# An input also laid out channels first, a projection centred once, and its scale applied to the result

## What was changed

The host also hands over `x_t`, the input with channels first. It is loaded by DMA straight into `xu`, the stationary operand of the projection. The transposes of the input, their copies on ScalarE, and the product of ones with the bias go. The gain is multiplied into the projection's weights as before, and once, in the start, the mean over the 512 features is taken out of the weights. The rows are still loaded, now in halves of 256 features and for mean and variance alone; one power gives the inverse deviations of all three tiles. VectorE scales the product, adds the bias (`token_sum`) and applies the ReLU (`token_relu`) into one of two buffers `h0`, which replaces ScalarE's ReLU and its copy from `h0n` to `h0`. Steps of the ahead work move; in the start, 16 small powers become one; the weights of the projection are loaded ahead of the input. The core of the diff:

```diff
-AT_X, AT_TOK, AT_T1 = (13, 24, 35), (23, 27, 37), (32, 40, 46)
-AT_BC, AT_DELTA, AT_U = 47, (48, 49), (51, 53)
-AT_ABS, AT_EXP, AT_LN = 50, 51, 52
-AT_OUT, AT_T2, AT_GATE = (59, 60), (67, 68), 70
+AT_TOK, AT_T1 = (22, 27, 32), (33, 38, 43)
+AT_BC, AT_DELTA, AT_U = 45, (47, 48), (50, 52)
+AT_ABS, AT_EXP, AT_LN = 49, 50, 51
+AT_OUT, AT_T2, AT_GATE = (59, 60), (67, 69), 71
 TURN = 72
-AT_GEXP, AT_WT, AT_B2 = 73, 78, (80, 82)
-AT_GATES, AT_INIT, AT_H0 = 79, 84, 21
+AT_GEXP, AT_WT, AT_B2 = 75, 79, (81, 83)
+AT_GATES, AT_INIT = 80, 84
...
-X_STATS, H_STATS = (2, 9, 16), (14, 18, 22)
-X_ROWS, H_ROWS = (6, 12, 19), (17, 21, 25)
-X_POWER, H_POWER = (8, 20, 32), (29, 35, 42)
-X2_ROWS, X2_LOW, GATE_SUM, GATE_ROWS = 0, 2, 3, 5
+X_HALVES, X_VAR, X_POWER = (0, 2, 4, 6, 8, 10), 11, 22
+TOK_SUM, H_STATS, H_ROWS = (12, 15, 18), (13, 16, 19), (16, 19, 22)
+H_POWER = (28, 33, 38)
+X2_ROWS, X2_LOW, GATE_SUM, GATE_ROWS = 0, 2, 4, 6
 X2_POWER = 64
-LOAD_1, LOAD_2, LOAD_NEXT, STORE = 9, 15, 22, 10
-AHEAD = set(AT_X + AT_TOK + AT_T1 + AT_U + AT_DELTA) | {AT_BC}
+LOAD_X, LOAD_T, STORE = (2, 4, 6, 8, 10, 12), (1, 15, 18), 10
...
+        h0 = [sb(f"h0{n}", [P, NT, D]) for n in range(2)]
+        tokb_r = sb("tokb_r", [P, D])
...
+            def load_x(b, k):
+                sp.wait_ge(S["x_step"], 9 * b - 3 + 3 * (k // RF) + k % RF)
+                sp.dma_start(x_tok[:, :], x_v[b, k // RF, :, (k % RF) * D:(k % RF) * D + D]).then_inc(S["x_in"], 16)
+            def load_turned(b, j):
+                if j == 0:
+                    sp.wait_ge(S["tap_done"], KC * DH * b)
+                else:
+                    sp.wait_ge(S["tok_psum"], NT * b + j)
+                sp.dma_start(xT0_s, x_t[b, j]).then_inc(S["xT_in"], 16)
...
+                    for j in range(NT):
+                        if ahead and n == LOAD_T[j]:
+                            load_turned(b + 1, j)
+                    for k in range(NT * RF):
+                        if ahead and k < NT * RF - 1 and n == LOAD_X[k]:
+                            load_x(b + 1, k + 1)
+                        if ahead > 1 and k == NT * RF - 1 and n == LOAD_X[k]:
+                            load_x(b + 2, 0)
...
+                if n == N_TOK // 16:
+                    for j in range(NT):
+                        sp.dma_start(first_rows[j], x_v[0, j]).then_inc(S["x_in"], 16)
+                    for j in range(NT):
+                        sp.dma_start(place(0, j)[0], x_t[0, j]).then_inc(S["xT_in"], 16)
...
-            def turn_x(b, j, s=0):
-                pe.wait_ge(S["xhat0_ready"], NT * b + j + 1)
-                x_rows, _, bank = place(b, j, s)
+            def tokens(b, j):
+                turned, bank = place(b, j)
+                pe.wait_ge(S["xT_in"], 16 * NT if isinstance(b, int) and b == 0 else 16 * (NT * b + j + 1))
                 for k in range(FK):
-                    last = nc.tensor.transpose(bank[:, k * P:(k + 1) * P], x_rows[:, k * 128:(k + 1) * 128],
-                                               ident[0:P, 0:P])
-                last.then_inc(S["xT0_psum"], 1)
-            def tokens(b, j, s=0):
-                _, turned, bank = place(b, j, s)
-                pe.wait_ge(S["xT0_ready"], NT * b + j + 1)
-                mm(bank[0:P, 0:D], one.broadcast_to([1, P]), tokb_s, start=True, stop=False)
-                for k in range(FK):
-                    last = mm(bank[0:P, 0:D], turned[:, k * P:(k + 1) * P], tokw_s[:, k, :], start=False,
+                    last = mm(bank[0:P, 0:D], turned[:, k * P:(k + 1) * P], tokw_s[:, k, :], start=(k == 0),
                               stop=(k == FK - 1))
                 last.then_inc(S["tok_psum"], 1)
...
-                        pe.wait_ge(S["xT0_ready"], NT * b + j + 1)
                     if s == AT_TOK[j]:
-                        pe.wait_ge(S["h0n_ready"], NT * b + j + 1)
+                        pe.wait_ge(S["tok_out"], NT * b + j + 1)
...
+                mm(C[0:P, 0:D], bet_s[:, k:k + 1].broadcast_to([128, P]), tokw_s[:, k, :], start=(k == 0), stop=False)
+            mm(C[0:P, 0:D], one.broadcast_to([1, P]), tokb_s, start=False, stop=True).then_inc(S["beta_psum"], 1)
+            pe.wait_ge(S["ones_ready"], 1)
+            pe.wait_ge(S["tokw_ready"], 1)
             pe.wait_ge(S["tokb_ready"], 1)
-            pe.wait_ge(S["tokw_ready"], 1)
+            for k in range(FK):
+                last = mm(C[:, 0:D], ones, tokw_s[:, k, :], start=(k == 0), stop=(k == FK - 1))
+            last.then_inc(S["mean_psum"], 1)
+            pe.wait_ge(S["tokw_ready"], 2)
...
-            def input_turned(b, j, s=0):
-                act.wait_ge(S["xT0_psum"], NT * b + j + 1)
-                fn(place(b, j)[1], place(b, j, s)[2][:, 0:FK * P], ACT.Copy).then_inc(S["xT0_ready"], 1)
-            def token_rows(b, j, s=0):
-                act.wait_ge(S["tok_psum"], NT * b + j + 1)
-                wait(act, "h0_ready", b)
-                fn(h0n[:, j, :], place(b, j, s)[2][0:P, 0:D], ACT.Relu).then_inc(S["h0n_ready"], 1)
...
-                if s == AT_H0:
-                    act.wait_ge(S["h0n_ready"], NT * b + NT)
-                    wait(act, "acc_init", b)
-                    fn(h0[:, :, :], h0n[:, :, :], ACT.Copy).then_inc(S["h0_ready"], 1)
...
+            def x_stats(b, k):
+                dve.wait_ge(S["x_in"], 16 * (RF * NT * b - NT + k + 1))
+                dve.wait_ge(S["x_step"], 9 * b - 3 + 3 * (k // RF))
+                v.bn_stats(stx[:, k % RF, :], x_tok[:, :]).then_inc(S["x_step"], 1)
+            def x_moments(b, j):
+                dve.wait_ge(S["x_step"], 9 * b - 3 + 3 * j + RF)
                 dve.sem_inc(S["dve_passed"], 1)
+                v.bn_aggr(mvx[:, j, :], stx[:, :, :]).then_inc(S["x_step"], 1)
+            def x_variance(b):
+                dve.wait_ge(S["x_step"], 9 * b - 3 + 3 * NT)
+                v.tensor_scalar(xve[:, :], mvx[:, :, 1], EPS, None, ALU.add).then_inc(S["xvar_ready"], 1)
+            def token_sum(b, par, j):
+                dve.wait_ge(S["tok_psum"], NT * b + j + 1)
+                if j == 0:
+                    dve.wait_ge(S["xrstd_ready"], b + 1)
+                    if not (isinstance(b, int) and b < 2):
+                        dve.wait_ge(S["acc_init"], b - 1)
+                v.scalar_tensor_tensor(out=h0[par][:, j, :], in0=place(b, j)[1][0:P, 0:D], scalar=xrs[:, j:j + 1],
+                                       in1=tokb_r[:, :], op0=ALU.mult, op1=ALU.add).then_inc(S["tok_out"], 1)
+            def token_relu(b, par, j):
+                dve.wait_ge(S["tok_out"], NT * b + j + 1)
+                v.tensor_scalar(h0[par][:, j, :], h0[par][:, j, :], 0.0, None, ALU.max).then_inc(S["h0n_ready"], 1)
...
+            first_inputs()
+            dve.wait_ge(S["tokb_ready"], 1)
+            dve.wait_ge(S["tokw_ready"], 1)
+            dve.wait_ge(S["mean_psum"], 1)
+            for k in range(FK):
+                last = v.scalar_tensor_tensor(out=tokw_s[:, k, :], in0=C[:, 0:D], scalar=-1.0 / (D * RF),
+                                              in1=tokw_s[:, k, :], op0=ALU.mult, op1=ALU.add)
+            last.then_inc(S["tokw_ready"], 1)
+            first_tokens()
...
-                            variance(b + 1, j, 0)
                         if more and n == H_STATS[j] + 1:
-                            variance(b + 1, j, 1)
+                            variance(b + 1, j)
+                    if more and n == X_VAR:
+                        x_variance(b + 1)
                     scan(b, n, 0)
                     drive(b, n, 1)
                     for j in range(NT):
-                        if more and n == X_ROWS[j]:
-                            normalise(b + 1, j, 0)
+                        if more and n == TOK_SUM[j]:
+                            token_sum(b + 1, 1 - par, j)
                         if more and n == H_ROWS[j]:
-                            normalise(b + 1, j, 1)
+                            normalise(b + 1, 1 - par, j)
                     weigh(b, n, 0)
                     if n == 0:
                         y_begin(b)
                     if after and n == GATE_SUM:
                         gate_sum(b - 1)
                     for j in range(NT):
-                        if more and n == X_STATS[j]:
-                            stats(b + 1, j, 0)
+                        if more and n == TOK_SUM[j]:
+                            token_relu(b + 1, 1 - par, j)
                         if more and n == H_STATS[j]:
-                            stats(b + 1, j, 1)
+                            stats(b + 1, 1 - par, j)
+                    for k in range(RF * NT):
+                        if more and n == X_HALVES[k]:
+                            x_stats(b + 1, k)
                     scan(b, n, 1)
                     for j in range(NT):
-                        if more and n == X_STATS[j]:
-                            moments(b + 1, j, 0)
                         if more and n == H_STATS[j]:
-                            moments(b + 1, j, 1)
```

(213 more changed lines are left out.)

18 lines of the change are left out of this document (7 added, 11 removed).

## What the kernel has to compute

```python
h = x.reshape(B, T // 2, 512)                       # B = 8, 375 tokens
mu, var = mean(h, -1), mean((h - mu) ** 2, -1)
h = (h - mu) * rsqrt(var + EPS) * ln_gamma + ln_beta
h = relu(h @ W.T + b)                               # 256 channels
h = h + attn(layernorm(h))                          # scan over time, 32 states
h = h + ffn(layernorm(h))                           # 8 experts, 256 -> 1024 -> 256, gated
```

## Where the time went without the edit

| | before |
|---|---|
| median of 3 runs | 1445.77 us (1442.06 to 1446.97) |
| profiled execution, its own time | 1446.67 us |
| its span | 1444.9 us |
| PE busy | 1233.9 us (85%) |
| VectorE (DVE) busy | 1092.1 us (76%) |
| ScalarE (ACT) busy | 1109.0 us (77%) |
| GpSimd (POOL) busy | 1112.9 us (77%) |
| DMA moved | 128.42 MB, 89 GB/s |

### Profiler output for the unedited kernel

One profiled execution on the slowest core, in us unless ns is written; L12 is line 12 of the kernel. 1 busy time (PEld: TensorE's weight loads), 2 busy tenths in 40 slices (PEclk: granted clock), 3 DMA queues, 4 the chain that ended last, 5 costly groups with the idle time before them and its releaser, 6 DMA issues. The chain is left out here.

```text
span 1444.9 us, 27670 instructions
## 1 busy us (share of the span) xinstructions
PE 1233.9 (85%) x8580; PEld 894.0 (62%) x8580; DVE 1092.1 (76%) x1958; ACT 1109.0 (77%) x2048; POOL 1112.9 (77%) x1098
## 2 busy tenths in 40 slices
PE   5203253999999999999999999999999999999997
PEld 3102122777766777767677776777767776777775
DVE  2789868998699969996999789986999698930000
ACT  2777753888778878887888888787888788976665
POOL 0577764888789878997799878987898798965654
PEclk9555555999999999999999999999999999999999
DMA  7274522434144414342344224441434144400000
GB/s 243 66 233 146 180 56 59 106 100 101 38 113 98 111 34 108 105 107 51 82 123 102 77 58 112 106 100 38 116 99 102 35 110 101 110 4 12 2 1 11
DMA packets 92815, 128.42 MB, mean 89 GB/s; under 512 B 9211, under 2 KB 87356, under 8 KB 92660
## 3 DMA queue, kind: packets, MB, share of 16 engines
q1 hardware_dynamic: 86100, 116.09, 31.4%
q10 hardware_dynamic: 6560, 10.49, 2.2%
HBM read 122.70 MB, written 3.84 MB: 88 GB/s over the span
## 5 line engine op out<-in xcount | busy, mean ns | idle before, releaser
L1182 POOL TENSOR_TENSOR fa<-fa 128x375 f16<-128x375 f32 x512 | 448.4, 884 | 171.4 <-ACT fa L755 171.1
L560 PE MATMUL O<-w_hi,fa 128*128 128x256 f16 x3072 | 576.1, 273 | 1.6 <-POOL fa L1182 1.6
L1027 DVE TENSOR_TENSOR_SCAN V<-decay,V 128x375 f32<-128x375 f32 x512 | 476.8, 931 | 74.4 <-ACT decay L730 74.4
L1170 POOL TENSOR_TENSOR y<-y,hs 128x750 f32<-128x750 f32 x256 | 426.5, 1666 | 79.1 <-DVE hs L1037 73.0
L753 ACT ACTIVATE fa<-Z,hb_s,zs 128x375 f32<-128x375 f32 x512 | 342.5, 669 | 139.2 <-PE Z L546 127.8
L560 PE MATMUL O<-w_lo,fa 128*128 128x256 f16 x1536 | 418.9, 273 | 0.0
L755 ACT ACTIVATE fa<-Z,hb_s,zs 128x375 f16<-128x375 f32 x512 | 343.2, 670 | 2.7 <-PE O L560 2.7
L560 PEld LDWEIGHTS O<-w_hi,fa 128*128 128x128 f16 x3072 | 300.9, 98 | 62.9 <-POOL fa L1182 4.1
L730 ACT ACTIVATE decay<-dl,chan_s 128x374 f32<-128x374 f32 x512 | 281.9, 609 | 0.9 <-DVE dl L948 0.7
L1037 DVE TENSOR_TENSOR hs<-crow,V 128x375 f32<-128x375 f32 x512 | 273.3, 534 | 0.3
L1021 DVE TENSOR_TENSOR V<-brow,V 128x375 f32<-128x375 f32 x512 | 269.1, 526 | 5.0 <-DMA brow<-bc_kept 4.7
(11 more groups left out here) (161 smaller groups left out, 992.5 us busy)
## 6 DMA issues: line engine op xcount, KB each, us to landing
brow<-bc_kept SPq DMA_DIRECT2D x256, 187.5 KB, 3.1
crow<-bc_kept SPq DMA_DIRECT2D x256, 187.5 KB, 3.0
x_tok<-in_x SPq DMA_DIRECT2D x22, 250.0 KB
fa<-in_w ACTq DMA_DIRECT2D x4, 1024.0 KB, 5.9
w_hi<-in_w ACTq DMA_DIRECT2D x3, 1024.0 KB, 6.3
w_lo<-in_w ACTq DMA_DIRECT2D x3, 1024.0 KB, 7.9
out<-fa SPq DMA_DIRECT2D x8, 375.0 KB
w_hi<-in_w SPq DMA_DIRECT2D x2, 1024.0 KB, 10.1
```

The source lines that it names most:

```text
L560: last = mm(O[:, b, cols], hp[hq][:, s % HR, t * P:t * P + 128], w2p[wp][:, e, j, :], start=(j == 0 and n == 0 and t != 1), stop=(j == HJ ...
L1027: v.tensor_tensor_scan(drv[:, h, :], decay[:, n % DR, h, :], drv[:, h, :], 0.0, ALU.mult, ALU.add).then_inc(S["scan_done"], 1)
L1170: g.tensor_tensor(y[:, :, :], y[:, :, :], hs[:, n % SL, :, :], ALU.add).then_inc(S["y_added"], 1)
L1182: g.tensor_tensor(hp[1][:, s % HR, 0:T], h32[:, s % HR, :], hp[0][:, s % HR, 0:T], ALU.subtract).then_inc(S["lo_done"], 1)
```

## Expected

TensorE was taken to bound the expert phases; 1.9 us of transposes, 2.1 of bias products and 2.9 of idle time saved, less 1 to 2 of waits, left about 5.2 us in six phases, 31 us: 1415 us, range 1400 to 1433.

## Timing with the edit

Run time went up by 3.3%.

The changed kernel takes 1493.49 us, median of four runs (1489.46 to 1495.76); the kernel before, also four runs, takes 1446.01 us (1442.06 to 1446.97). The ratio is 1.0331, 95% interval 1.0301 to 1.036: slower by 47 us. The profiled execution took 1494.03 us, its span is 1492.2 us.

The account below looks back on a forecast made before the run.

Parts of the forecast that it names:

- TensorE sets the pace, and loses 4 us of products a phase: Expert phases: TensorE, busy 144.78 of 150 us, is the bound; a batch loses 1.9 us of transposes, 2.1 of bias products.
- The wait for the normalised rows, 2.9 us a phase, is won: TensorE's idle time before the input's transposes, waiting for normalised rows, goes: 2.9 us in each of six phases.
- The new waits cost 1 to 2 us a phase: Late loads into the one transposed-input buffer and TensorE waiting for VectorE's sums take back 1 to 2 us a phase.
- The strongest way to the other side: Late-load and VectorE-sum waits cost 3 us per tile, 9 a phase against 6.9 saved: about 1458 us; chance of slower 0.07.
- VectorE stays level: VectorE loses the normalising of the rows but gains the sum and the ReLU, so its work stays about level.
- The start is level: The start loses transposes and copies, gains the centring, and its DMA carries the input twice; counted as no change.
- Not all of it is returned: Of 41 us saved over six phases, about 31 come back, as other engines stand close behind and new waits arise.

## Afterwards

### Why the prediction was wrong

The measured outcome, 47 us slower, has one main cause with two parts: two small pieces of work stand too late in the order of their engines, so that other engines wait for them in each of the six phases with ahead work (the phases that normalise and project a later batch beside the experts). GpSimd took the power of the input's variance at step 22 of a batch, and VectorE, which needs it to scale the first projected tile (the token sum), stood still 5.7 us a phase. The sync queue issued the loads of the second and third transposed tile behind its copies of rows 15 and 18 for the scan, and TensorE waited 6.4 us a phase for them. With the power alone moved to step 19 the kernel took 1459.3 us, with the loads alone moved to rows 13 and 16 it took 1455.5, and with both moved 1429.5: of the 64 us between that and 1493.5, each alone gives about half or a little more (34 and 38). With both moved the kernel is faster than the one before (ratio 0.9904, interval 0.987 to 0.9937), so the rest of the change, with VectorE's added sums and the moved steps, is not what made it slower.

The main forecast was that TensorE sets the pace, loses 6.9 us a phase, and gets back about 5.2 of them, since the new waits would cost 1 to 2 us. Point by point:

- **TensorE sets the pace, and loses 4 us of products a phase.** The pace was right for the kernel before; the products went. But in the six phases TensorE's busy time fell only from 887.9 to 885.9 us, where 6 x 4 = 24 us were to go. The granted clock of those phases is 0.96 to 0.98, where it was 1.00. One minus the clock, times TensorE's busy time, summed over windows of half a microsecond, is an estimate of what half clock cost its work: 15.5 us, most of the saving; the other 6 to 7 us are not accounted for. With the loads alone moved the same estimate is 12.7 us, with the power alone 8.5, with both 8.1.
- **The wait for the normalised rows, 2.9 us a phase, is won.** That wait went (17.0 us in all), but TensorE's idle time in the six phases rose from 30.9 to 77.6 us.
- **The new waits cost 1 to 2 us a phase.** This is the step that failed, and no row stood behind its size. The late load was named and sized too small: TensorE waited 38.4 us for it, 6.4 us a phase. VectorE's stop for the power, 34.3 us, 5.7 us a phase, was not in the sum at all; the prediction spoke of TensorE waiting for VectorE's sums, not of VectorE waiting for GpSimd. Nor was TensorE's wait for the low halves, the float16 remainders of the first layer's results that GpSimd hands to the second layer: 31.1 us, where it was 0.7.
- **The strongest way to the other side,** late loads and VectorE's sums at 9 us a phase for 1458 us, had the late loads right, but not GpSimd's power, and was still 35 us short; all outcomes slower than before had a chance of 0.07 together.
- **VectorE stays level.** Right: 1092.1 and 1093.3 us busy.
- **The start is level.** Nearly: the first of the phases' copies comes 5.6 us later, of which one step of some 2.4 us is its own new place. With the loads moved it comes 6.1 us sooner, so the late loads seem to cost there as well, by one trace of each.
- **Not all of it is returned.** Right in direction, once the two waits are taken out: with both pieces moved the six phases take 908.7 us against 918.8, a gain of 10 of the 41 us counted. TensorE's idle time is 32.1 us, as before, since 27.4 us of waits for GpSimd's low halves stand where the 17.0 us of waits for rows were.

The first placement could be read from the diff. State n of the scan stands at step n x 56 / 32: the token sum in state 12 is at step 21, and the power it needs is at step 22 of GpSimd, which in the trace was begun at 608.34 us, 4.8 us after VectorE had come to the sum. For the loads the diff alone does not say it. By the kernel's waits a row goes out when the scan is done with the row two before it, so the load behind row 15 goes out after state 13, near step 24, and the one behind row 18 after state 16, near step 29; the products that need them are at steps 27 and 32. One step is about 2.4 us (153 / 64), and a load of a transposed tile took a median of 3.5 us from issue to landing, so by the steps it is in time. In the traces VectorE's scan runs behind TensorE's steps: even with the power moved, a third tile's load went out 1.25 us before its product was due, and TensorE waited 2.13 us.

The late power also makes the loads later. The sync queue takes its work in order, and the rows ahead of a load wait until VectorE has used the buffer; so VectorE's stop also moves the load. With the power alone moved, TensorE's waits for the input fell from 38.4 to 20.1 us. The Trainium skill says in "DMA: Bandwidth & Descriptors", section "Anatomy of one DMA — SWDGE (gpsimd) path", that DMA engines do not wait on semaphores and that such a wait happens on the issuing sequencer. That section is about DMAs that GpSimd issues; for the sync engine's queue here the trace agrees: the buffer was free at 602.04 us and the load was issued at 616.50, half a microsecond after the row copy ahead of it, which had waited for VectorE's product that ended at 615.98.

After the wait TensorE ran at 1.2 GHz for a few microseconds (granted clock 0.50 and 0.69 in two windows of 4 us), and the product that took 1.89 us for the first tile took 3.46 for the second. The Trainium skill describes this in "TensorE: Matmul & The Clock Gate", section "HAM oscillation — how this bites in real kernels", for tiles that wait for a load and then start cold; the trace agrees for the second tile of all six phases, whose products took 3.5 to 3.8 us after waits of 3.9 to 4.4 us. But the loads are not the only cause: with the loads moved early, and no wait for the input left, the clock still fell seven times in the six phases, against nine before that edit, four of them at a wait of 2.2 us for VectorE's late third sum. With the power moved it fell five times, with or without the loads.

Left open: why GpSimd makes the low halves late after the change. With both pieces moved 27.4 us of that wait remain; the two phases in which the clock never fell take 147 us, the others, with one or two falls, 152 to 157, so part of the missing gain goes with that wait and the clock after it, but no run takes them away. That the power at step 19 or 20 makes no difference (1429.5 and 1427.5 us) shows only that the choice between these two steps does not matter.

### What to carry to other kernels

When work is woven into fixed steps of several engines, put the step at which each result is made beside the step at which it is needed, on one scale, before counting what is saved; here a result due one step of 2.4 us after its use cost the engine that needed it 5.7 us in every phase. Leave room on that scale, since an engine can run behind its steps, as VectorE's scan did. A load belongs behind the event that frees its buffer, not behind other copies of the same queue that wait for something else. And an engine that has less to do still pays when it has to stop, since TensorE's clock falls with it.

### What the runs showed of the hardware

The clock can fall after a short stop, and need not. In one phase of the changed kernel TensorE was busy without a break from 625 to 633 us at a granted clock of 1.00, then idle for 2.19 us before the third tile's product, and the granted clock from 637 to 641 us was 0.57. Of the six stops of 2.2 to 2.4 us before a third tile's product two were followed by a fall; after the other four the product took 2.0 us, and for the first of them the granted clock stayed at 1.00:

```profile
629.00:633.00 4.00, 4.00 (x33) 1.00 0.28 69
633.00:637.00 4.00, 1.81 (x12) 1.00 0.60 178
637.00:641.00 4.00, 4.00 (x17) 0.57 0.30 71
...
635.80 2.53 PE L397 MATMUL C<-tokw_s,xu 128*125 128x256 f32 x8 [2.19 <-DMA xu<-in_x_t]
...
314.42 1.96 PE L397 MATMUL C<-tokw_s,xu 128*125 128x256 f32 x8 [2.28 <-DMA xu<-in_x_t]
...
314.00:318.00 4.00, 3.58 (x22) 1.00 0.40 111
```

A 250 KB load with rows of 2,000 bytes took a median of 3.5 us to land in the midst of the scan's row copies.
